# Second layer's attention: PSUM banks and TensorE's order dealt anew

**Trace summary.** One profiled execution on the slowest core, in us unless ns is written; L12 is line 12 of the kernel. 1 busy time (PEld: TensorE's weight loads), 2 busy tenths in 40 slices (PEclk: granted clock), 3 DMA queues, 4 the chain that ended last, 5 costly groups with the idle time before them and its releaser, 6 DMA issues.

```text
span 138.8 us, 2762 instructions; the slowest of 8 cores (133.5 to 138.8 us)
## 1 busy us (share of the span) xinstructions
PE 125.6 (91%) x1040; PEld 89.7 (65%) x1040; DVE 85.8 (62%) x260; ACT 56.0 (40%) x117; POOL 37.6 (27%) x77
## 2 busy tenths in 40 slices
PE   7699996999999999989999997999999889676893
PEld 2488985997666786647788484479664456554372
DVE  0079879977868870346787679653594983821322
ACT  4108416829482362711481300192145055158140
POOL 1113899832239920002622100340400000000110
PEclk9999999999999985577799999999999999999999
DMA  3899998500000000000000000000000000000000
GB/s 71 247 246 273 337 327 304 193 5 0 0 7 2 0 5 0 0 0 5 0 0 0 2 5 0 0 0 0 0 0 5 0 0 5 0 5 0 0 0 19
DMA packets 2498, 7.15 MB, mean 52 GB/s; under 512 B 198, under 2 KB 1462, under 8 KB 2230
## 3 DMA queue, kind: packets, MB, share of 16 engines
q1 hardware_dynamic: 2342, 6.72, 15.8%
q10 hardware_dynamic: 144, 0.27, 0.6%
HBM read 6.92 MB, written 0.07 MB: 50 GB/s over the span
## 4 chain that ended last, share of the span: by engine, by line
PE 74%; DVE 11%; ACT 5%; issue 4%; DMA 3%; POOL 1%; ACTq 0%; DVEq 0%
PE pp L314 66%; ACT window L947 4%; DVE early L1143 3%; DMA xT<-xt 3%; PE pp L469 3%; DVE nm L1560 3%; PE pp L599 2%; DVE early L1507 2%; PE pp L374 1%; ACT hT L799 1%; DVE xn L1149 1%; DVE mx L1272 1%; ACT early L824 1%; PE pp L685 1%; PE pp L745 1%
## 5 line engine op out<-in xcount | busy, mean ns | idle before, releaser
L966 POOL TENSOR_TENSOR rstd<-var,mhalf 128x2 f32<-128x2 f32 (+1 forms) x11 | 7.5, 683 | 75.6 <-DVE var L1149 75.6
L314 PE MATMUL pp<-zeros 128*128 128x512 bf16 x89 | 26.0, 422 | 1.0 <-POOL zeros L968 1.0
L799 ACT ACTIVATE hT<-pp,shf,scl 128x256 f32<-128x256 f32 (+1 forms) x11 | 6.1, 553 | 26.9 <-PE pp L469 26.8
L314 PEld LDWEIGHTS pp<-zeros 128*128 128x128 bf16 x89 | 9.1, 107 | 9.4 <-issue 3.4
L947 ACT ACTIVATE window<-pp 128x512 f32<-128x512 f32 x16 | 8.3, 603 | 8.0 <-PE pp L314 8.0
L1560 DVE TENSOR_REDUCE nm<-pp 128x1 f32<-128x512 f32 x16 | 10.1, 684 | 2.1 <-PE pp L314 2.1
L314 PE MATMUL pp<-hT,w_sb 128*128 128x256 f32 (+1 forms) x48 | 10.1, 355 | 0.0
L314 PEld LDWEIGHTS pp<-hT,w_sb 128*128 128x128 f32 x48 | 7.8, 197 | 2.3 <-ACT hT L799 1.7
L1143 DVE TENSOR_TENSOR X<-pp,Xb 128x256 f32<-128x256 f32 (+1 forms) x8 | 3.1, 391 | 8.6 <-PE pp L314 8.6
L873 ACT ACTIVATE gT<-pp,w_sb 128x256 f32<-128x256 f32 x16 | 7.1, 474 | 2.1 <-PE pp L314 2.0
L314 PEld LDWEIGHTS pp<-wff2g,gT 128*128 128x128 f32 x64 | 7.5, 192 | 0.1
(11 more groups left out here) (238 smaller groups left out, 262.6 us busy)
## 6 DMA issues: line engine op xcount, KB each, us to landing
wm_sb<-wm SPq DMA_DIRECT2D x1, 1290.0 KB, 14.1
w_sb<-w SPq DMA_DIRECT2D x1, 1068.5 KB, 18.4
early<-adj SPq DMA_DIRECT2D x2, 440.0 KB
rw_sb<-rows SPq DMA_DIRECT2D x1, 832.0 KB, 15.5
w_sb<-w SPq DMA_DIRECT2D x1, 798.5 KB, 16.9
w_sb<-w SPq DMA_DIRECT2D x1, 706.0 KB, 19.3
w_sb<-w SPq DMA_DIRECT2D x1, 287.0 KB, 4.9
xT<-xt ACTq DMA_DIRECT2D x1, 266.0 KB, 4.5
```

The source lines that it names most:

```text
L314: return pe.matmul(o, l, r, start=start, stop=stop)
L799: return act.activation(o, i, ACT.Identity, bias=bias, scale=scale)
L966: return pool.tensor_tensor(o, a, b, op)
```

**Timings so far.**

| | us |
|---|---|
| median of 3 runs | 142.52 (140.07 to 143.05) |
| the profiled execution's own time | 140.6 |
| its span on the slowest core, core 3 | 138.8 |
| spans of the 8 cores | 133.5 to 138.8 |
| TensorE busy in that span | 125.6 (91%) |
| VectorE busy | 85.8 (62%) |
| ScalarE busy | 56.0 (40%) |
| TensorE's share of the chain that ended last | 74% of the span |

**Reference program.**

```python
q, k, v = jnp.split(xw @ W_qkv + b_qkv, 3, axis=-1)      # xw: (windows, 128, 128)
q = _rope(q.reshape(B * nw, WIN, H, DH))                 # WIN 128, H 8, DH 16
k = _rope(k.reshape(B * nw, WIN, H, DH))
v = v.reshape(B * nw, WIN, H, DH)
scores = jnp.einsum('bqhd,bkhd->bhqk', q, k) / jnp.sqrt(jnp.float32(DH))
attn = jax.nn.softmax(scores, axis=-1)
o = jnp.einsum('bhqk,bkhd->bqhd', attn, v).reshape(B, L, D)
o = o @ W_out + b_out
x = res + g_msa * o
```

**Patch.** The second half's banks are other ones. Half of the first keys by queries moves ahead of the turns of the second half's queries and keys; three score products of the second half stand together; the zero products are placed otherwise, two of them as additions of zeros to a bank (`keep_adding`). The last subtraction of maxima stands ahead of the values of the groups 2 and 3, the values lie in four banks in place of three, VectorE copies them in four copies in place of three, and both token turns come behind all values, with a pair of zero products after each.

```diff
--- before.py
+++ after.py
@@ -47,8 +47,9 @@
 S3 = NT + 1
 Q3 = 32
 NP1, WE = 2, 4
-S1_BANK, ST1_BANK = ((2, 3, 4, 5), (6, 4, 5, 7)), ((0, 1, 2, 3), (6, 4, 1, 2))
-TURN1 = (7, 0, 5)
+S1_BANK, ST1_BANK = ((2, 3, 4, 5), (6, 7, 4, 5)), ((0, 1, 2, 3), (6, 7, 1, 2))
+TURN1 = (5, 0, 0)
+V1_BANK = ((4, 0), (5, 3))
 R2 = 64
 NMAX = 32
 NEG = -9000000000000000.0
@@ -226,7 +227,7 @@
 
         def values_bank1(p, r):
 
-            return 3 if p == 0 else (6, 0)[r // 2]
+            return V1_BANK[p][r // 2]
 
         def turned_max1(n):
             return bank(TURN1[n])[:, 0:P // 2].bitcast(BF16)
@@ -312,6 +313,12 @@
         def _(eng):
             def mm(o, l, r, start=True, stop=True):
                 return pe.matmul(o, l, r, start=start, stop=stop)
+
+            def keep_adding(k, n):
+
+                for i in range(n):
+                    mm(bank(k).rearrange("p (a q) -> p a q", q=P), zeros[:, :], zeros[:, :].unsqueeze(1).to_broadcast([P, 4, P]),
+                       False, False)
 
             def keep_warm(k, n):
 
@@ -579,8 +586,7 @@
                             last.then_inc(sem("st1"), 1)
 
             def l1_values(p, rs):
-                if p or rs[0] == 0:
-                    claim(eng, values_bank1(p, rs[0]), "os1", p + 1 + (rs[0] > 0))
+                claim(eng, values_bank1(p, rs[0]), "os1", 2 * p + 1 + (rs[0] > 0))
                 eng.wait_ge(sem("vv"), p + 1)
                 eng.wait_ge(sem("ones_v"), 2)
                 for r in rs:
@@ -592,10 +598,8 @@
 
             def l1_tokens(p, k):
                 claim(eng, k, "otok1", NP1 * (p + 1))
-                eng.wait_ge(sem("os1"), p + 1)
                 for r in range(G3):
-                    if p == 1 and r == 2:
-                        eng.wait_ge(sem("os1"), 3)
+                    eng.wait_ge(sem("os1"), 2 * p + 1 + r // 2)
                     last = pe.transpose(bank(k)[:, tile_cols(r)], os1[:, p, r, :], ident)
                 last.then_inc(sem("ot1_mm"), 1)
 
@@ -618,14 +622,15 @@
             eng.wait_ge(sem("consts3"), 4)
             for r in range(G3):
                 l1_scores(0, r)
-            keep_warm(7, 3)
+            l1_keys(0, (0, 1))
+            keep_warm(6, 1)
             l1_qkT(1)
-            keep_warm(0, 3)
-            l1_keys(0, range(G3))
-            l1_scores(1, 0)
-            l1_scores(1, 1)
+            keep_warm(2, 2)
+            l1_keys(0, (2, 3))
+            for r in range(G3 - 1):
+                l1_scores(1, r)
             l1_turn_max(0, 0)
-            l1_scores(1, 2)
+            keep_adding(0, 2)
             l1_less_max(0, 0, range(G3))
             l1_scores(1, 3)
             l1_turn_max(1, 1)
@@ -634,16 +639,17 @@
             l1_keys(1, (2, 3))
             l1_values(0, (0, 1))
             l1_turn_max(2, 1)
+            l1_less_max(2, 1, (2, 3))
             l1_values(0, (2, 3))
-            l1_less_max(2, 1, (2, 3))
             l1_values(1, (0, 1))
+            l1_values(1, (2, 3))
             l1_tokens(0, 7)
-            l1_values(1, (2, 3))
-            l1_tokens(1, 4)
-            keep_warm(5, 2)
-            o_turn1(0, 5)
+            keep_warm(6, 2)
+            l1_tokens(1, 6)
+            keep_warm(2, 2)
+            o_turn1(0, 1)
             o_proj1(0, 2)
-            o_turn1(1, 1)
+            o_turn1(1, 4)
             modulations(2)
             o_proj1(1, 7)
             keep_warm(4, 3)
@@ -910,8 +916,8 @@
                 eng.wait_ge(sem("oT_mm"), b + 1)
                 ident_act(oT[:, half(b)], bank(k)[:, 0:TG], W("bv1")).then_inc(sem("oT"), 1)
 
-            oT_evac1(0, 5)
-            oT_evac1(1, 1)
+            oT_evac1(0, 1)
+            oT_evac1(1, 4)
             mlp_act(0, W("bff1_1"))
 
 
@@ -1472,13 +1478,14 @@
             l1_maximum(1, 3)
             l1_parts(1, slice(2, 4))
             l1_mT(2, slice(P // 2, P))
-            l1_out(0, slice(0, 4), 2)
+            l1_out(0, slice(0, 2), 1)
+            l1_out(0, slice(2, 4), 2)
             l1_out(1, slice(0, 2), 3)
+            l1_out(1, slice(2, 4), 4)
             l1_sums(0, 7)
-            l1_out(1, slice(2, 4), 4)
             l1_token(0, 7)
-            l1_sums(1, 4)
-            l1_token(1, 4)
+            l1_sums(1, 6)
+            l1_token(1, 6)
             for b in range(G):
                 add_residual(0, ("proj_mm", 0), (2, 7)[b], b)
                 norm_stats(1, b, False)
```

**After the run.** Faster: a run takes 2.9% less time than it did.

The changed kernel took 138.16 us (median of 4, 136.03 to 139.13) against 141.31 us for the kernel before (median of 4, 140.07 to 143.05), a ratio of 0.971 with a 95% interval of 0.963 to 0.980: faster by 2.9%. Every ratio that is given with an interval compares the fast executions of the two kernels alone, while the medians are over all executions, so that 138.16 to 141.31 would give 0.978. The profiled execution took 139.13 us; its slowest core's span was 137.2 us, and its slowest cores are those that lost the clock for 7 us or more. Read it core by core, then.

The account below looks back on a forecast made before the run. The prediction took a TensorE chain, its length set by the granted clock, to bound the kernel. It summed 142.5 + 0.7 (cost at full clock) - 1.7 (shorter clock fall) = 141.5 us, range 137.0 to 144.3.

Parts of the forecast that it names:

- The granted clock bounds this stage: Second layer's attention: a TensorE chain whose length follows the granted clock; core 4 at 1.000 took 133.5 us, slowest core 138.8.
- At full clock the change costs 0.7 us: Second layer's attention at full clock: -0.2 + 0.45 + 0.59, about 0.8 us longer, less some 0.1 us hidden.
- The 0.2 us gained at the last exponentials: ScalarE's last two exponentials, at 53.30 us before, start about 0.2 us earlier with the subtraction ahead of the values.
- the token step: VectorE's token step, at 55.52 us before, moves back some 0.45 us because the first token turn comes after all values.
- the second pair: Two zero products between the two token turns, ahead of the output turn, add 0.59 us.
- The clock's fall is shortened on the slowest core by a third of 5.3 us, not taken away: Slowest core: zero products in the weak stretch shorten or delay the half-clock fall, giving back 1.7 us of 5.3 us.
- The other side: Clock stays full in this stage on every core: 5.3 us come back less 0.7, about 138 us; no chance of its own.
- One zero product fewer ahead of the turn: Zero products: one fewer stands ahead, set beside two moved into the wait for the first maxima; no size given.

**Why the prediction was right in direction and range, and too small.**

The main cause of the gain is the granted clock of TensorE in the second layer's attention: two zero products of 128x512, put right behind the first turn of maxima, keep it at full speed on most cores, provided that three score products of the second half already stand ahead of that turn. In TensorE's order as it was before, the same two zero products behind the same turn showed no gain: 142.50 us, ratio 1.010 (0.980 to 1.040), with 24 of 32 cores below 0.98. With the two zero products taken out of the changed kernel it took 140.31 us, a ratio of 0.998 to the kernel before, and 79 of 80 cores had a mean clock below 0.98; the whole change took 138.16 us, ratio 0.971, with 6 of 32 such cores. Such a count takes in falls in every stage; in the one profiled execution of each, the clock fell in this stage on 6 of 8 cores before, on all 8 without the two products, and on 3 of 8 after the change.

The steps of the prediction, one by one:

- **The granted clock bounds this stage.** Right. A core at full clock took 133.5 us before and 133.6 after; the cores that lost it in this stage took 136.2 to 138.8 us before and 136.4 to 137.2 after.
- **At full clock the change costs 0.7 us.** Wrong for this stage; there it cost 0.05 us. From the start of the first half's maxima to the output turn it is 56.37 - 43.63 = 12.74 us before and 56.40 - 43.61 = 12.79 us after. (Over the whole execution the cores at full clock took 133.2 us before, mean of 36, and 133.5 after, mean of 14, a difference no larger than the spread of single cores.) The 0.2 us gained at the last exponentials was there (53.30 to 53.10). Two terms were sized too large: the token step moved by 0.07 us and not 0.45, since taking the first token turn (0.63 us) out from between the values let the last of them and VectorE's last copy come earlier (the copy at 54.74 us in place of 55.18); and the second pair, 0.59 us, ran for the most part while TensorE waited for that copy. With this pair taken out the stage took 12.60 us, so it costs about 0.17 us, and the sum had charged it in full.
- **The clock's fall is shortened on the slowest core by a third of 5.3 us, not taken away.** This is the step that failed; no row stood behind the third. On many cores it was taken away from the stage: from six cores of eight at half speed around 54 us to three in the profiled executions, and over all executions from 274 of 312 cores below a mean of 0.98 to 6 of 32, with 14 of 32 at full clock throughout and 12 at about 0.987. A shorter fall came as well: on the three cores that still fell in the stage it lasted some 7.5 us, where four of the six before had 10.5 to 11 us. By the medians the clock gave back about 3.2 us (141.31 - 138.16 = 3.15, and the 0.05 us above), where the sum had 1.7 us. It was not more, since the slowest of eight cores sets the time and in three of the four executions at least one core was still below 0.98; the fourth took 136.03 us. The forecast had -1.0 us net, and gave no change within 2% the largest chance, 0.44, against 0.37 for what came, faster by over 2%.
- **The other side: the clock holds on every core, all 5.3 us come back less 0.7, and the time is about 138 us.** The mechanism is nearer to the outcome than the forecast itself, but that the number agrees with 138.16 us is in part luck: it was counted from 142.5 us, and the kernel before came out at 141.31 us, while on the other hand the clock didn't hold on every core.
- **One zero product fewer ahead of the turn.** Misread: ahead of the first turn of maxima stand three zero products where six had stood. With the pair behind the turn it is five. The sum had no term for it.
- **The second pair of zero products.** The prediction set it beside the first. Without it the kernel took 138.58 us, ratio 0.976 (0.965 to 0.988), and no effect of it on the clock is resolved; the first pair carries the gain.

What the prediction couldn't have had from the rows is that the parts work only together. Both pairs in the old order gave 142.01 us, ratio 1.013 (1.003 to 1.023), for there the first pair delayed the first exponentials by 0.7 us, the stage took 13.53 us at full clock in place of 12.74, and the clock was lost on 34 of 40 cores all the same. The new order without the pairs took 140.60 us, ratio 1.002, with all 80 cores below 0.98. The first part of the new order, up to the first subtraction of maxima, with its banks and the first pair, on the old kernel, gave 138.07 us, ratio 0.981 (0.972 to 0.990), so that the values in four banks and the last subtraction ahead of them aren't the cause.

In this stage the granted clock is 0.50 or 1.00, and the falls of six cores of the kernel before start between 48 and 52.5 us. The Trainium skill, page "TensorE: Matmul & The Clock Gate", section "What's actually happening", says that a gate passes half or all of the array's clock pulses, depending on how busy the array has lately been, and that the moment of a change varies as the monitor runs free of the kernel. With the two levels and the varying moment the trace agrees.

Open is why the pair needs the order. The runs show that with one score product behind it 31 of 40 cores were below 0.98 (141.68 us beside 142.30 before), and that 1.87 us passed from the pair to the first exponentials where the changed kernel has 0.95 us. How the chip weighs those products when it grants the clock was not measured, and the banks and the three zero products fewer ahead of the turn weren't tried apart from the rest.

**What to carry to other kernels.**

On a chip whose cores each keep or lose the clock by themselves, read the granted clock of every core in the stage, and compare the cores at full clock with each other: if these haven't moved, the new order gained nothing by itself, and what counts is how many cores fall, when and for how long. Here falls of about 4 us behind the stage cost two cores nothing that shows, while falls of some 7.5 us in it took three cores to 136.4 to 137.2 us. Zero products can be tried cheaply in TensorE's true waits, found at full clock: there one pair cost next to nothing and another 0.17 of its 0.59 us. Both pairs in the old order, the first of them ahead of work on the path, made the stage 0.8 us longer and didn't hold the clock. Test such a pair and the order around it together and apart, for here either alone gave a ratio of 1.00 to 1.01 and both gave 0.97.

**What the runs showed of the hardware.**

A TensorE that is busy by the profile isn't safe from the half clock. Before, core 3 was busy for 4.00 of 4.00 us from 52 to 56 us, at 0.50, with a DMA share of 0.00; its products there were of 32 or 8 rows, or 32 columns wide, but for one turn of maxima. The Trainium skill, page "TensorE: Matmul & The Clock Gate", section "HAM oscillation — how this bites in real kernels", tells of a clock that is lost in waits for DMA between bursts of matmuls; here there was no such wait in the stretch.

Two zero products of 0.59 us together, in an execution of 134 us and in the new order, decided between 79 of 80 and 6 of 32 cores with a mean clock below 0.98. That so little work in one place does so much was not expected.
